# Scores of a 64-feature cross-attention on half the rows of the array, and mixtures of 64 columns, in a six-layer Perceiver kernel

### What is the reference?

```
def bitnet_linear(x, W, b):
    w_scale = max(mean(|W|), 1e-5);  qW = sign(W) * (|W| > 0.5 * w_scale)
    i_scale = max(max(|x|), 1e-8) / 127;  qx = clip(round(x / i_scale), -128, 127)
    return (qx @ qW.T) * (w_scale * i_scale) + b

image = bitnet_linear(bitnet_linear(ctx, W_d2v, b_d2v), W_img, b_img)   # [16, 512, 128]
fused = bitnet_linear(layernorm(x), W_txt, b_txt)                       # [16, 32, 128]
for Wa, ba in ((W_att0, b_att0), (W_att1, b_att1)):                     # two rounds
    kv = bitnet_linear(image, Wa, ba)                                   # [16, 512, 64]
    k = concat([kv, kv], -1)                                            # [16, 512, 128]
    attn = softmax(einsum('bse,bpe->bsp', fused, k) / sqrt(128))
    fused = fused + 0.1 * einsum('bsp,bpe->bse', attn, k)
```

### What was edited?

**Scores.** The sum of the two halves goes to columns 0 to 63 of `tmp` for one pair of token tiles and to columns 64 to 127 for the other (two additions, nothing is cleared). A score matmul has 64 rows instead of 128: in round 0 batches 0 to 7 (tiles 0 and 1) use partitions 0 to 63 and batches 8 to 15 (tiles 2 and 3) partitions 64 to 127, in round 1 the reverse. The matmuls of tiles t and t+2 are issued in turns and share one `sc_ps`. From there on the tiles go in the order 0, 2, 1, 3 (`PAIR_ORDER`).

**Keys.** For this, chunks 8 to 15 need W_att1's features on partitions 0 to 63 and W_att0's on 64 to 127: a second copy of the ternary weights with its halves exchanged (`tern[:, 512:640]`), a scale `M_SCB` and a bias `M_ATS` with theirs exchanged.

**Mixtures.** A mixture streams 64 columns, and VectorE's addition reads them twice from PSUM.

The diff, cut to its core; the first pieces are ScalarE's, those from line 717 on VectorE's, those from line 1165 on TensorE's:

```
+        M_ATS, M_WB, M_SCB = 27, 28, 29
+        PAIR_ORDER = (0, 2, 1, 3)
...
@@ -439,11 +441,14 @@
+                    scale = s1(M_SC + layer)
+                    if c >= NCH // 2 and swapped is not None:
+                        scale, bias = s1(M_SCB), swapped
...
@@ -489,16 +494,16 @@
-                for t in range(T):
-                    act.wait_ge(s["sc_max"], T * j + t + 1)
+                for n, t in enumerate(PAIR_ORDER):
+                    act.wait_ge(s["sc_max"], T * j + n + 1)
                     if j:
-                        act.wait_ge(s["sc_tp"], t + 1)
+                        act.wait_ge(s["sc_tp"], T)
...
@@ -717,6 +722,8 @@
                     V.tensor_copy(sm[64:128, M_WA:M_WA + 1], sm[64:128, M_WS + 4:M_WS + 5])
+                    V.tensor_copy(sm[0:64, M_WB:M_WB + 1], sm[0:64, M_WS + 4:M_WS + 5])
+                    V.tensor_copy(sm[64:128, M_WB:M_WB + 1], sm[64:128, M_WS + 3:M_WS + 4])
...
@@ -735,6 +742,8 @@
+                if layer == 2:
+                    V.tensor_tensor(s1(M_SCB), s1(M_WB), s1(M_SI + 2), ALU.mult)
                 last.then_inc(s["scale_ready"], 1)
...
@@ -749,6 +758,12 @@
                 elif layer == 1:
+                    dve.wait_ge(s["ternary"], 5)
+                    dve.wait_ge(s["ld_cols"], 16)
+                    V.tensor_copy(tern[:, 512:576], tern[:, 448:512])
+                    V.tensor_copy(tern[:, 576:640], tern[:, 384:448])
+                    V.tensor_copy(sm[0:64, M_ATS:M_ATS + 1], cols[64:128, K_ATT:K_ATT + 1])
+                    V.tensor_copy(sm[64:128, M_ATS:M_ATS + 1], cols[0:64, K_ATT:K_ATT + 1])
                     weight_scales(1)
...
@@ -805,35 +820,34 @@
-                if j:
-                    V.memset(tmp[:, :, 0:64], 0.0)
-                else:
-                    V.memset(tmp[:, :, 64:128], 0.0)
-                V.tensor_tensor(tmp[:, :, 64 * j:64 * j + 64], fused[:, :, 0:64], fused[:, :, 64:128], ALU.add)\
-                    .then_inc(s["fk_tok"], 1)
+                for h in range(2):
+                    c = 64 * (j ^ h)
+                    V.tensor_tensor(tmp[:, 2 * h:2 * h + 2, c:c + 64], fused[:, 2 * h:2 * h + 2, 0:64],
+                                    fused[:, 2 * h:2 * h + 2, 64:128], ALU.add).then_inc(s["fk_tok"], 1)
...
+                    f = fused[:, t, :].rearrange("p (a n) -> p a n", a=2)
+                    V.scalar_tensor_tensor(f, PS[:, MIX_BANK[n], 0:64].unsqueeze(1).broadcast_to([128, 2, 64]),
+                                           s1(M_RD + t), f, ALU.mult, ALU.add).then_inc(s["pv_read"], 1)
...
@@ -1165,6 +1179,8 @@
+                    if layer == 2 and c >= NCH // 2:
+                        w = tern[:, 512:640]
...
@@ -1181,42 +1197,45 @@
-                for t in range(T):
+                for t in range(2):
                     if j:
-                        pe.wait_ge(s["kp_l"], t + 1)
+                        pe.wait_ge(s["kp_l"], t + 3)
                     for b in range(4):
-                        c = 128 * t + 32 * b
-                        last = mm(PS[32 * b:32 * b + 32, t, :], xT[:, c:c + 32], big[:, 0, chunk(4 * t + b)])
+                        for h in range(2):
+                            p0, c = 64 * (j ^ h), 128 * (t + 2 * h) + 32 * b
+                            last = mm(PS[32 * b:32 * b + 32, t + 2 * h, :], xT[p0:p0 + 64, c:c + 32],
+                                      big[p0:p0 + 64, 0, chunk(4 * (t + 2 * h) + b)])
                     last.then_inc(s["sc_ps"], 1)
...
-                            last = mm(PS[32 * b:32 * b + 32, MIX_BANK[t], 0:128],
-                                      wt[:, t, 128 * k + 32 * b:128 * k + 32 * b + 32],
-                                      big[:, 1, c:c + 64].unsqueeze(1).broadcast_to([128, 2, 64]),
+                            last = mm(PS[32 * b:32 * b + 32, MIX_BANK[n], 0:64],
+                                      wt[:, t, 128 * k + 32 * b:128 * k + 32 * b + 32], big[:, 1, c:c + 64],
```

More of the change, by code:

```diff
@@ L480, in _ @@
             quantise(2, big[:, 0, :], 128)
-            ctx_evacuate(2, col(K_ATT))
+            ctx_evacuate(2, col(K_ATT), swapped=s1(M_ATS))
             def key_high(c, bank):
@@ L491, in _ @@
                 affine(xT[:, :], PS[:, 7, :], scale=float(D) ** -0.5).then_inc(s["fkT"], 1)
-                for t in range(T):
-                    act.wait_ge(s["sc_max"], T * j + t + 1)
+                for n, t in enumerate(PAIR_ORDER):
+                    act.wait_ge(s["sc_max"], T * j + n + 1)
                     if j:
-                        act.wait_ge(s["sc_tp"], t + 1)
+                        act.wait_ge(s["sc_tp"], T)
                     nc.scalar.activation(work[:, t, :], PS[:, t, :], ACT.Exp, bias=s1(M_NMX + t),
                                          accum_out=s1(M_DEN + t)).then_inc(s["sc_exp"], 1)
[L498 to L501, removed]
+                for n in range(1, T, 2):
+                    act.wait_ge(s["sc_tp"], T * j + n + 1)
+                    nc.scalar.copy(wt[:, PAIR_ORDER[n], :], PS[:, 5, :]).then_inc(s["sc_teva"], 1)
+                    key_high(4 * j + n // 2, n // 2)
                 for c, bank in KEYS_AFTER_ROUND[j]:
@@ L816, in _ @@
                         key_low(c, bank)
-                for t in range(T):
-                    dve.wait_ge(s["sc_ps"], T * j + t + 1)
+                for n, t in enumerate(PAIR_ORDER):
+                    dve.wait_ge(s["sc_ps"], 2 * j + n // 2 + 1)
                     V.tensor_reduce(s1(M_NMX + t), PS[:, t, :], AX, ALU.max, negate=True).then_inc(s["sc_max"], 1)
-                dve.wait_ge(s["fk_tok"], j + 1)
+                dve.wait_ge(s["fk_tok"], 2 * j + 2)
                 V.scalar_tensor_tensor(fused[:, :, :], row(R_A0 + 128 * j).unsqueeze(1).broadcast_to([128, T, D]), 0.1,
                                        fused[:, :, :], ALU.mult, ALU.add)
-                for t in range(0, T, 2):
-                    dve.wait_ge(s["sc_tp"], T * j + t + 1)
-                    V.tensor_copy(wt[:, t, :], PS[:, 4 + t % 2, :]).then_inc(s["sc_tev"], 1)
+                for n in range(0, T, 2):
+                    dve.wait_ge(s["sc_tp"], T * j + n + 1)
+                    V.tensor_copy(wt[:, PAIR_ORDER[n], :], PS[:, 4, :]).then_inc(s["sc_tev"], 1)
                 key_low(4 * j, 0)
@@ L832, in _ @@
                 ternary_of((5 + j,))
[L833 to L836, removed]
+                for n, t in enumerate(PAIR_ORDER):
+                    dve.wait_ge(s["pv_ps"], T * j + n + 1)
+                    f = fused[:, t, :].rearrange("p (a n) -> p a n", a=2)
+                    V.scalar_tensor_tensor(f, PS[:, MIX_BANK[n], 0:64].unsqueeze(1).broadcast_to([128, 2, 64]),
+                                           s1(M_RD + t), f, ALU.mult, ALU.add).then_inc(s["pv_read"], 1)
                 dve.wait_ge(s["pv_read"], T * j + T)
@@ L1183, in _ @@
             for j in range(2):
-                pe.wait_ge(s["fk_tok"], j + 1)
+                pe.wait_ge(s["fk_tok"], 2 * j + 2)
                 transpose_rows(7, tmp, ident).then_inc(s["fk_tp"], 1)
@@ L1204, in transposed, with mixed @@
                     for k in range(4):
-                        last = nc.tensor.transpose(PS[:, 4 + t % 2, tile(k)], work[:, t, tile(k)], ident)
+                        last = nc.tensor.transpose(PS[:, 4 + n % 2, tile(k)], work[:, t, tile(k)], ident)
                     last.then_inc(s["sc_tp"], 1)
-                def mixed(t):
-                    if t % 2:
-                        pe.wait_ge(s["sc_teva"], 2 * j + t // 2 + 1)
+                def mixed(n):
+                    t = PAIR_ORDER[n]
+                    if n % 2:
+                        pe.wait_ge(s["sc_teva"], 2 * j + n // 2 + 1)
                     else:
-                        pe.wait_ge(s["sc_tev"], 2 * j + t // 2 + 1)
+                        pe.wait_ge(s["sc_tev"], 2 * j + n // 2 + 1)
                     for k in range(4):
```

14 lines of the change are left out of this document (7 added, 7 removed).

### What did one profiled run look like?

One profiled execution on the slowest core, in us unless ns is written; L12 is line 12 of the kernel. 1 busy time (PEld: TensorE's weight loads), 2 busy tenths in 40 slices (PEclk: granted clock), 3 DMA queues, 4 the chain that ended last, 5 costly groups with the idle time before them and its releaser, 6 DMA issues.

```text
span 359.5 us, 7808 instructions
## 1 busy us (share of the span) xinstructions
PE 282.0 (78%) x3060; PEld 170.6 (47%) x3061; DVE 239.4 (67%) x570; ACT 174.9 (49%) x316; POOL 58.9 (16%) x182
## 2 busy tenths in 40 slices
PE   0029494879998899599999996757999999867954
PEld 0013431434463578464445553245566666643842
DVE  4699898975879968449733445585476777436744
ACT  3769695974446664440100000435587787721440
POOL 3033050800000021020002001222222222202102
PEclk9999678898999999989999999667699999995995
DMA  6990000000002999591000000000000000000000
GB/s 166 253 366 4 1 0 2 1 2 1 2 4 41 209 222 232 158 391 31 1 0 0 0 2 0 0 1 0 5 4 5 4 5 5 6 2 1 4 2 29
DMA packets 6320, 19.41 MB, mean 54 GB/s; under 512 B 1156, under 2 KB 2692, under 8 KB 5252
## 3 DMA queue, kind: packets, MB, share of 16 engines
q1 hardware_dynamic: 6277, 18.82, 19.2%
HBM read 12.07 MB, written 0.26 MB: 34 GB/s over the span
## 4 chain that ended last, share of the span: by engine, by line
PE 55%; DVE 29%; ACT 5%; DMA 4%; issue 3%; SPq 2%; POOL 0%; DVEq 0%; ACTq 0%
PE PS L1095 51%; DVE sm L734 5%; DMA cx<-ctx_in 4%; DVE yq L741 3%; DVE big L794 3%; PE PS L1284 2%; DVE w L897 2%; DVE sm L896 1%; DVE yq L985 1%; DVE yq L803 1%; ACT sa L422 1%; SPq L269 1%; DVE tern L982 1%; ACT xT L531 1%; ACT xT L422 1%
## 5 line engine op out<-in xcount | busy, mean ns | idle before, releaser
L1049 DVE TENSOR_REDUCE sm<-PS 128x1 f32<-128x512 f32 x64 | 42.9, 689 | 25.8 <-PE PS L1095 23.2
L587 ACT ACTIVATE yq<-PS,sm 128x512 f32<-128x512 f32 x44 | 29.8, 687 | 10.0 <-PE PS L1095 9.2
L322 POOL TENSOR_TENSOR rstd<-veps,mhalf 128x1 f32<-128x1 f32 x24 | 12.6, 549 | 134.5 <-DVE veps L622 134.5
L422 ACT ACTIVATE big<-PS,cols,sm 128x512 f32<-128x512 f32 (+1 forms) x40 | 32.3, 872 | 1.3 <-PE PS L1095 1.2
L1095 PE MATMUL PS<-sa,w 128*32 128x36 f32 (+1 forms) x320 | 30.8, 280 | 2.4 <-ACT w L554 2.4
L1095 PE MATMUL PS<-yq 128*128 128x384 f32 x96 | 31.1, 486 | 0.0
L1095 PE MATMUL PS<-diag,ones 128*128 128x128 f32 x14 | 4.6, 424 | 33.6 <-DVE diag L667 24.6
L1095 PE MATMUL PS<-big,yq 96*128 96x512 f16 x64 | 26.3, 417 | 5.2 <-DVE sm L1049 2.5
L1095 PE MATMUL PS<-yq,big 99*128 99x128 f16 x256 | 26.1, 226 | 5.5 <-issue 2.3
L531 ACT COPY xT<-PS 128x512 f32<-128x512 f32 x5 | 2.9, 588 | 51.1 <-PE PS L1284 51.1
L1095 PEld LDWEIGHTS PS<-yq,big 99*128 99x128 f16 x256 | 17.5, 101 | 18.1 <-issue 15.5
(11 more groups left out here) (246 smaller groups left out, 577.6 us busy)
## 6 DMA issues: line engine op xcount, KB each, us to landing
big<-yq SPq DMA_DIRECT2D x24, 256.0 KB, 5.4
cx<-ctx_in SPq DMA_DIRECT2D x8, 384.0 KB, 11.2
w<-w_in SPq DMA_DIRECT2D x9, 256.0 KB, 4.7
yq<-w_in SPq DMA_DIRECT2D x1, 2304.0 KB, 10.8
wa<-wa_in SPq DMA_DIRECT2D x1, 1156.0 KB, 18.6
sa<-wx_in SPq DMA_DIRECT2D x1, 768.0 KB, 14.6
rows<-rows_in SPq DMA_DIRECT2D x1, 580.0 KB, 16.2
tern<-rows_in SPq DMA_DIRECT2D x1, 512.0 KB, 8.7
```

Source lines behind the costliest of these rows:

```text
L322: pool.tensor_tensor(rstd[:, t:t + 1], veps[:, t:t + 1], mhalf[:, t:t + 1], ALU.pow)\
L422: return nc.scalar.activation(o, i, func, bias=bias, scale=scale, **kw)
L587: nc.scalar.activation(pt(i), PS[:, ST_BANK[i % 2], :], ACT.Exp, scale=s1(M_ES))\
L1049: V.tensor_reduce(s1(M_MX + i % 8), PS[:, S_BANK[i % 3], :], AX, ALU.max, negate=True)\
```

### What were the times without the change?

| | us |
|---|---|
| median of 3 runs (lowest, highest) | 361.68 (361.33, 361.83) |
| the profiled execution's own time | 361.33 |
| its span in the profile | 359.5 |
| TensorE matmuls busy | 282.0 (78%) |
| VectorE busy | 239.4 (67%) |
| ScalarE busy | 174.9 (49%) |
| GpSimd busy | 58.9 (16%) |

### What was predicted before the run?

The chain was taken to alternate: VectorE ahead of the rounds and ending round 1, TensorE's scores within them. Reduction of `fused` -3.26, added VectorE work +1.1, so -2.2 on 361.33 gives 359.2 us; range 357.5 to 361.3.

### What happened to the run time?

The edit saved 1.1% of the run time.

| | before | after |
|---|---|---|
| median (lowest to highest), us | 361.73 (361.33 to 361.83), 4 runs | 357.88 (357.23 to 358.26), 4 runs |
| the profiled execution's own time | 361.33 | 357.68 |
| its span | 359.5 | 355.9 |

The ratio is 0.9894, with a 95% interval of 0.9877 to 0.9911: 3.85 us less by the medians, 3.65 by the profiled executions. Forecast were 359.2 (a gain of 2.2 on the profiled execution) and, as rival 3, 357.9. In all that follows, the ratios leave out every execution more than 1.5% above the fastest of its kernel, the medians leave none out, and the traces of runs 2 and 5 are of such slower executions.

What follows compares the result with a forecast made beforehand.

Steps and rivals of the forecast that it cites:

- rival 3: Round 0's scores: the added 1.1 us fills the quiet stretch, clock stays full, last maximum 1.24 earlier: 357.9 us; chance 0.30.
- Scores: TensorE's scores: two groups on separate row halves overlap, so a pair costs one group's 0.85 us at full clock.
- Rival 1: Scores: the row halves take turns, a pair costs two groups, gain shrinks to 0.3: 362.1 us; chance 0.07.
- Mixtures: TensorE's mixtures: 32 records at 13 ns, 0.42 instead of 0.84 us, saving 0.41 or so each.
- give way to VectorE's work: Each round: only the first mixture stands on the path; VectorE's own work hides the others.
- Ahead of the maxima: VectorE's chain before layer 2's maxima: added instructions in three places cost +1.1 us in all (0.6 to 1.2).
- (a): Layer 0, VectorE: two added one-column copies, each some 0.15 us, cost +0.3.
- (b): Layer 1, VectorE: four copies behind the quantisations, the first 64-column bf16 copy waiting for GpSimd: +0.7 us.
- (c): Layer 2, VectorE: one 1-element product behind the reciprocal, +0.1 us (0 to 0.15).
- Rounds 0 and 1, clock half in round 0: Both rounds: with round 0's clock low as before, the reduction of `fused` comes 3.26 us earlier.
- With the clock low as long as before: Round 0's scores: TensorE's clock stays half as long as before, so the pairs reach VectorE at 81.78 and 83.48.
- I cost it at no change: Everything from the reduction of `fused` on: same work in the same order, no change in time.

Runs made afterwards that it cites:

- run 2: Kernel before with only the mixtures cut to 64 columns, scores as before: median 358.24 us, ratio 0.984 (0.979 to 0.990).
- run 5: The changed kernel unchanged, measured again on another chip: median 357.62 us, ratio to the kernel before 0.989 (0.986 to 0.993).
- run 3: Changed kernel with mixtures of 128 columns again, only the row-half scores left: median 358.94 us, ratio to the kernel before 0.995 (0.993 to 0.997).
- Run 11: Changed kernel with the six copies moved into VectorE's wait for layer 1's spread maximum, measured again: 357.25 us, ratio to the kernel before 0.994 (0.989 to 0.999).
- run 4: Changed kernel with its six added copies moved to VectorE's wait for layer 1's spread maximum: 355.08 us, ratio to the kernel before 0.984 (0.980 to 0.988).
- run 1: Kernel before plus only the changed kernel's seven added VectorE instructions, results unused: median 361.13 us, ratio 1.000 (0.997 to 1.004).
- run 6: Kernel before plus eight unused filler products on TensorE ahead of round 0's scores: median 360.49 us, ratio 1.004 (0.999 to 1.008).
- run 7: Kernel of run 4 plus filler products on TensorE ahead of round 0's scores: 356.41 us, ratio to the kernel before 0.986 (0.982 to 0.990).
- run 12: Kernel of run 9 plus the filler products on TensorE: median 353.54 us, ratio to the kernel before 0.989 (0.984 to 0.994).
- run 9: Kernel of run 4 with VectorE's two ternary computations moved into its idle time in round 0: 354.09 us, ratio to the kernel before 0.984 (0.978 to 0.990).
- run 8: Changed kernel issuing four score matmuls of one row half, then four of the other, instead of alternating: 357.64 us, one run.
- run 10: Kernel before with only VectorE's two ternary computations moved into its idle time in round 0: 359.16 us, ratio 0.999 (0.995 to 1.003).

### Why was the prediction right?

The direction, the range and the parts held; the point was 1.3 us too high, and 1.24 of it is one term, the clock in round 0.

- **Scores.** A pair was to cost what one group did, 0.85; it costs 0.84, measured at full clock. Rival 1 (3.4 to 3.7 us of scores per round) is out: 1.95.
- **Mixtures.** 0.42 without tail as row 9 had it. That the other three would "give way to VectorE's work" holds on VectorE; that they also end the key products in time was in the working of round 0, and run 3 gives its size, 0.59.
- **Ahead of the maxima.** +1.0 was forecast for (a) and (b); A grew by 1.02. Of (b) the place was slightly off: the first bf16 copy still ran, the second was the one that waited for GpSimd, until 44.59 + 5.98 = 50.57. Why the first, 0.16 us long within GpSimd's last operation, wasn't held isn't shown:

```profile
44.59 5.98 POOL L344 TENSOR_SCALAR yq<-big,sm 128x512 f32<-128x512 f32 x7 [14.26 <-DVE sm L665]
...
49.93 0.16 DVE L763 COPY tern<-tern 128x64 bf16<-128x64 bf16 x1
...
50.01 0.59 DVE L764 COPY tern<-tern 128x64 bf16<-128x64 bf16 x1
```

  From layer 2's maxima to the first work behind `kv` are 26.67 us before and 26.59 after (79.07 - 52.48): the product of (c) costs nothing that shows, forecast +0.1.
- **Rounds 0 and 1, clock half in round 0.** Forecast 3.26 earlier from the end of the evacuations. Run 11 is that case: 26.66 instead of 30.03 (107.97 - 77.94), 3.37 earlier.
- **The same, clock full.** Forecast 3.26 + 1.24 = 4.50; the changed kernel has 25.38, 4.65 earlier. VectorE's 3.77 us and TensorE's wait for the sums came as written.
- **The term that failed** is "With the clock low as long as before" in round 0. The profiled execution was in the other state, which rival 3 had at 0.30 and 357.9; measured are 357.88. So close a match is luck: it depends on which state an execution falls into, and the reason that I gave rival 3, the shift of 1.1 us, isn't borne out. In run 4 there is no shift and no fall, in run 5 the shift and the fall.
- **The later layers.** "I cost it at no change": C is 251.5 in both. That it agrees so well is luck too, as C differed by up to 5.6 us between the traces (last section).

What stays open is why the clock falls in one execution and not in another of the same program, and how often it does in the kernel before on either chip. Between the two profiled executions the account closes, its first two terms being the difference in B, split by run 1: 2.76 for the shorter scores and mixtures, 1.71 for the clock (29.85 - 28.14, before and run 1), 0.18 for the clearing ahead of the first addition (78.12 - 77.94), 0.08 in layer 2, less 1.02 for the copies, is 3.71; the context's maxima ended 0.19 later in that execution, and the reduction came 3.52 earlier. How much of the 3.85 us between the medians is the clock's, traces of one execution each don't tell. At equal clock the stretches give 2.76 + 0.18 + 0.08 - 1.02 = 2.00 us, 0.6%. On another chip the changed kernel had the same ratio, 0.989 (run 5), and its interval, 0.7 to 1.5% below the kernel before, lies above that; yet on that chip the filler of run 6 gained nothing. So some 2 us of the gain are shown by stretches at equal clock, and for the rest the clock is a cause seen in single traces, not shown in the medians.

### What carries over to other kernels?

A product of half the contraction can share the array with another of the same kind, if its data can be brought to the other rows cheaply; here the exchange of the weights' halves did it, and the bookkeeping took 1.0 of some 3 us only because it stood on the busiest engine instead of in its idle time. Ask of a shortened step which engine is late next, at each place where it is waited for: here VectorE's own work, and moving that gave another 1.5 us which in the kernel before was worth 0.2. Where the granted clock of one profile enters the sum, give both states, and compare traces stretch by stretch at the same state.

### What did the runs show of the hardware that was not expected?

Executions of the same instructions behind the reduction of `fused` (C) lasted from 247.5 to 253.0 us in 14 traces, 5.6 us for a part in which no edit changes an instruction; this is more than the whole change. Two of them, runs 4 and 7, as windows over all of C (span, TensorE's busy time first, the granted clock behind GpSimd's):

```profile
103.89:352.60 248.71, 208.85 (x2488) 132.61 (x2488) 152.55 (x376) 104.08 (x168) 35.38 (x127) 0.92 0.19 49
```

```profile
103.16:356.20 253.04, 213.61 (x2488) 136.53 (x2488) 152.81 (x376) 104.17 (x168) 35.59 (x127) 0.90 0.18 48
```

TensorE is busy 4.8 us longer in the second, at a mean clock of 0.90 instead of 0.92, while VectorE's and ScalarE's busy times agree within 0.3 us. So most of the 4.3 us between them fits TensorE's clock. In run 12 C is shorter still, 247.5, with 0.91; that isn't explained by it.

Of the 14 traces three had TensorE busy with filler (6, 7, 12; the clock stayed full). Of the eleven others the clock fell in round 0 in five (before, 2, 5, 9, 11) and stayed in six (after, 1, 3, 4, 8, 10). Two programs are among them both ways: the changed kernel (5 and after) and the one with hidden copies (11 and 4).

A second thing: two f32 matmuls on separate row halves, each with its own four column strips, run at the full rate of both: eight tiles at once need 0.84 us for 16 records of 512 columns, where four 32-column strips on all 128 rows need (3.64 - 0.28) / 4 = 0.84 for 8 (run 1).
